# First layer of a two-layer token mixer: the product taken from raw transposed input with centred weights, the inverse root applied at eviction, the rotation done token by token and transposed afterwards

**Profiler page.** The page is one execution under the profiler, slowest core; times in us unless marked ns, Lnnn a source line. Parts: engine busy times, 40 slices in busy tenths (PEclk is TensorE's granted clock), DMA queues, the critical chain, the costliest instruction groups (busy, mean ns, idle before and its releaser), DMA issues.

```text
span 146.8 us, 3059 instructions; the slowest of 8 cores (144.7 to 146.8 us)
## 1 busy us (share of the span) xinstructions
PE 111.8 (76%) x990; PEld 85.5 (58%) x990; DVE 119.0 (81%) x636; ACT 75.1 (51%) x152; POOL 76.0 (52%) x145
## 2 busy tenths in 40 slices
PE   0799879975999998989799999706000995979983
PEld 0797427725957748567679954206000995856972
DVE  0688796998698596998359489999999999899670
ACT  4007973616577664646710444470998020999601
POOL 3235696699979997559908268664101531200000
PEclk9999999997899999999999999995555555799689
DMA  3999980000000000000000000000000000000101
GB/s 115 245 317 310 326 297 4 4 0 0 2 2 0 4 0 0 0 2 0 0 4 0 0 2 0 0 0 2 0 0 0 7 4 4 0 0 0 40 4 36
DMA packets 2175, 6.37 MB, mean 43 GB/s; under 512 B 240, under 2 KB 624, under 8 KB 1776
## 3 DMA queue, kind: packets, MB, share of 16 engines
q1 hardware_dynamic: 2016, 6.11, 13.3%
q10 hardware_dynamic: 144, 0.07, 0.2%
HBM read 5.92 MB, written 0.26 MB: 42 GB/s over the span
## 4 chain that ended last, share of the span: by engine, by line
DVE 38%; PE 31%; POOL 19%; ACT 4%; issue 3%; DMA 3%; DVEq 0%; POOLq 0%; ACTq 0%
DVE bidx L1037 7%; POOL rs L718 6%; PE low_bank L338 5%; POOL pin L749 4%; POOL nm L716 4%; DVE eprod L1071 4%; DVE best L1030 3%; DVE posu L1052 3%; DVE X L1101 3%; POOL gcos L756 3%; PE low_bank L327 3%; DMA small<-small_w 3%; DVE rot L932 2%; PE pair_bank L291 2%; PE pair_bank L292 2%
## 5 line engine op out<-in xcount | busy, mean ns | idle before, releaser
L536 ACT ACTIVATE xn<-x_sb,sh,rs 128x128 f32<-128x128 f32 x28 | 11.6, 484 | 9.6 <-POOL sh L719 8.9
L718 POOL TENSOR_TENSOR rs<-ve,half_pow 128x4 f32<-128x4 f32 (+1 forms) x16 | 15.9, 995 | 0.0
L526 ACT ACTIVATE xn<-x_sb,sh,rs 128x128 f32<-128x128 f32 x28 | 11.6, 485 | 8.3 <-DVE sh L880 8.2
L458 PE MATMUL pair_bank<-Yw,X 128*128 128x16 f16 x128 | 6.9, 172 | 11.5 <-DVE X L1101 11.5
L948 DVE TENSOR_TENSOR_SCAN state<-decay,pin 128x512 f32<-128x512 f32 x8 | 9.8, 1225 | 5.7 <-POOL pin L749 5.7
L327 PEld LDWEIGHTS low_bank<-xn 128*128 128x128 f32 x64 | 8.6, 208 | 9.2 <-ACT xn L536 8.3
L458 PEld LDWEIGHTS pair_bank<-Yw,X 128*128 128x128 f16 x128 | 6.8, 100 | 11.9 <-DVE X L1101 11.8
L327 PE MATMUL low_bank<-xn 128*128 128x129 f32 x64 | 10.1, 304 | 4.4 <-ACT xn L536 3.6
L304 PE MATMUL out_bank<-scan_sb,gcos 128*128 128x128 f32 x60 | 11.9, 280 | 1.9 <-POOL gcos L756 1.9
L892 DVE BATCH_NORM_STATS2 st<-x_sb 128x6 f32<-128x128 f32 x60 | 12.9, 278 | 0.2
L756 POOL TENSOR_TENSOR gcos<-state,table 128x512 f32<-128x512 f32 x8 | 10.7, 1334 | 4.4 <-DVE state L948 4.4
(11 more groups left out here) (216 smaller groups left out, 330.5 us busy)
## 6 DMA issues: line engine op xcount, KB each, us to landing
x_sb<-x SPq DMA_DIRECT2D x8, 256.0 KB, 6.6
key_sb<-key_w SPq DMA_DIRECT2D x1, 1296.0 KB, 11.1
wq_sb<-query_w SPq DMA_DIRECT2D x1, 1024.0 KB, 13.8
expert_sb<-expert_w SPq DMA_DIRECT2D x1, 1024.0 KB, 16.6
scan_sb<-scan_w SPq DMA_DIRECT2D x1, 320.0 KB, 5.5
out_dram<-bias SPq DMA_DIRECT2D x2, 128.0 KB, 1.7
small<-small_w ACTq DMA_DIRECT2D x1, 65.0 KB, 3.9
```

The costliest lines, as they stand in the source:

```text
L458: pe.matmul(o, hot(m, t), Yw[:, m, t, 0, :], start=True, stop=False)
L718: chain.wait(chain.done(pool.tensor_tensor(rs[:, g, c], ve[:, g, c], half_pow[:, c], ALU.pow)))
```

**Starting point.**

| | before |
|---|---|
| time, median of 3 runs | 148.79 us (148.58 to 149.46) |
| the profiled execution: its own time / span of its slowest core | 148.62 us / 146.8 us |
| busy over the span: PE, PE weight loads | 111.8 us (76%), 85.5 us (58%) |
| busy over the span: DVE, ACT, POOL | 119.0 us (81%), 75.1 us (51%), 76.0 us (52%) |
| 0 to 16 us (start): PE, DVE, ACT, POOL busy | 11.24, 9.51, 5.87, 6.38 us |
| 16 to 40 us (groups, 24 us): PE, DVE, ACT, POOL busy | 19.34, 20.54, 12.98, 20.04 us |
| 40 to 63 us (groups, 23 us): PE, DVE, ACT, POOL busy | 22.09, 19.30, 15.74, 18.92 us |
| 63 to 75 us (end of the first layer): PE, DVE, ACT, POOL busy | 10.52, 8.15, 5.98, 9.32 us |
| chain that ended last, by engine | DVE 38%, PE 31%, POOL 19%, ACT 4% |

**Computes.**

```python
x = x + attn(layernorm(x))         # first layer, per group of 512 tokens
x = x + ffn(layernorm(x))          # second layer: product-key experts, BatchNorm over all tokens

def attn(x):                       # F = 64 frequencies, D = 128
    decay = sigmoid(x @ W_decay + b_decay)            # 512 x 64
    rot = cos(freqs * 0.1) + 1j * sin(freqs * 0.1)
    s = x @ W_spec                                    # 512 x 128
    u = s[..., :64] + 1j * s[..., 64:]
    h_t = (decay_t * rot) * h_(t-1) + u_t             # scan over the 512 tokens
    return concat(h.real, h.imag) @ W_out
```

**Modification.** A second copy of the input comes over the DMA, already transposed (channels x tokens, 2 MB more). The weights of spectrum and decay are centred once on the chip (multiplied by I - 1/128), so that the product of the raw transposed input needs no mean. The product now has the tokens on the partitions: four products of 128 tokens x 256 columns (spectrum, decay twice). The inverse root of each token is then a factor per partition, which ACT applies as it evicts the product from PSUM (`scaled`). The rotation is done in this layout (DVE: both cosine products and one sine product; POOL: the other sine product and the sum), with tables of 256 elements a partition where there were 512; then PE transposes the rotated input into PSUM, where the scan reads it, and the decays into PSUM, where ACT takes the sigmoid. The transposes of the normalised input, their copy to SBUF and the exchanged product are gone. The roots of the two layer norms, three or four groups apart, are taken in one operation on 8 columns; ACT adds the eps and negates the mean, which POOL did. The identity matrix is made on the chip. In the last group DVE makes half of `gcos`, and the statistics' small steps are on DVE.

```diff
--- before.py
+++ after.py
...
@@ -209,7 +211,8 @@
             wg = gelu
-        tp1, us, dec_p, out_p, aux_p, gram_p, own_p = bank[2], pair_bank, bank[3], bank[4], bank[5], bank[6], bank[7]
+        spec_p = [bank[c // 2][:, c % 2 * IN_W:(c % 2 + 1) * IN_W] for c in range(TILES)]
...
@@ -271,8 +278,7 @@
             def _(sp):
                 for g in range(GROUPS):
                     sp.dma_start(x_sb[:, g, :], x[g]).then_inc(x_in[g], 16)
-                    if g == 1:
-                        sp.dma_start(scan_sb[:, :], scan_w).then_inc(scan_in, 16)
+                    sp.dma_start(xT_sb[:, g, :], xT[g]).then_inc(xT_in[g], 16)
                 sp.dma_start(key_sb[:, :], key_w).then_inc(key_in, 16)
...
                 def spectrum(g):
-                    pe.wait_ge(xn1T_done, g + 1)
-                    after(pe, rotated, g)
-                    pe.matmul(us[:, 0:SEQ], wspec, xn1T[:, g % 2, :], start=True, stop=True)
-                    pe.matmul(us[:, SEQ:2 * SEQ], wswap, xn1T[:, g % 2, :], start=True, stop=True).then_inc(spec_mm, 1)
+                    pe.wait_ge(xT_in[g], 16)
+                    after(pe, scaled_act, g)
+                    if g == 1:
+                        pe.wait_ge(scaled_dve, 1)
+                    for c in range(TILES):
+                        m = pe.matmul(spec_p[c], xT_sb[:, g, c * P:(c + 1) * P], wc[:, :], start=True, stop=True)
+                        if c % HALF == HALF - 1:
+                            m.then_inc(spec_mm, 1)
...
+                def decays_transposed(g):
+                    pe.wait_ge(scaled_act, g + 1)
+                    if g == 0:
+                        pe.wait_ge(scaled_dve, 1)
                     after(pe, decay_done, g)
-                    pe.matmul(dec_p, wdec, xn1T[:, g % 2, :], start=True, stop=True).then_inc(decay_mm, 1)
+                    for c in range(TILES):
+                        m = pe.transpose(dec_p[:, c * P:(c + 1) * P], scaled[:, g % 2, c, 2 * F:], ident[:, :])
+                    m.then_inc(dec_mm, 1)
+                def tables_transposed():
+                    pe.wait_ge(tables, 1)
+                    for c in range(TILES):
+                        t = slice(c * P, (c + 1) * P)
+                        pe.transpose(aux_p[:, t], cosines[:, c, :, :].rearrange("p r f -> p (r f)"), ident[:, :])
+                        m = pe.transpose(own_p[:, t], sines[:, c, :, :].rearrange("p r f -> p (r f)"), ident[:, :])
+                    m.then_inc(table_mm, 1)
+                def inputs_transposed(g):
+                    pe.wait_ge(pin_done, g + 1)
+                    after(pe, scanned, g)
+                    for c in range(TILES):
+                        m = pe.transpose(pin_p[:, c * P:(c + 1) * P], pin[:, g % 2, c * P:(c + 1) * P], ident[:, :])
...
@@ -301,19 +336,12 @@
                     for c in range(TILES):
                         t = slice(c * P, (c + 1) * P)
                         o = last_p if g == LAST and c >= HALF else out_p
+                        if g == LAST and c == HALF:
+                            pe.wait_ge(gcos_dve, 1)
                         pe.matmul(o[:, t], gcos[:, g % 2, t], wout, start=True, stop=False)
                         m = pe.matmul(o[:, t], gsin[:, g % 2, t], woutsw, start=False, stop=True)
                         if c == TILES - 1 or (g == LAST and c == HALF - 1):
                             m.then_inc(out_mm, 1)
-                def transposed(g):
-                    pe.wait_ge(xn1_done, g + 1)
-                    if g <= 1:
-                        pe.wait_ge(xn1_dve, g + 1)
-                    after(pe, xn1T_done, g)
-                    for c in range(TILES):
-                        m = pe.transpose(tp1[:, c * P:(c + 1) * P], xn1[:, g % 2, c * P:(c + 1) * P], ident)
-                    m.then_inc(xn1_mm, 1)
...
+                    pe.matmul(aux_p[:, 0:P], ident[:, :], ident[:, :], start=True, stop=True)
                 pe.wait_ge(scan_in, 16)
-                for s in range(1, GROUPS + 1):
-                    spectrum(s - 1)
-                    if s >= 4:
-                        second_moments(s - 4)
-                    if s == 4:
+                pe.wait_ge(centre_done, 1)
+                pe.matmul(dec_p[:, 0:IN_W], centre[:, :], w_in, start=True, stop=True).then_inc(centre_mm, 1)
+                pe.wait_ge(wc_done, 1)
+                spectrum(0)
+                for s in range(GROUPS):
+                    if s >= 1:
+                        scan_out(s - 1)
+                    decays_transposed(s)
+                    if s == 0:
+                        tables_transposed()
+                    inputs_transposed(s)
+                    if s + 1 < GROUPS:
+                        spectrum(s + 1)
+                    if s >= 3:
+                        second_moments(s - 3)
+                    if s == 3:
                         for c in range(TILES):
-                            m = pe.transpose(own_p[:, c * P:(c + 1) * P], xn2[:, 0, c, 0:D], ident)
+                            m = pe.transpose(own_p[:, c * P:(c + 1) * P], xn2[:, 0, c, 0:D], ident[:, :])
                         m.then_inc(own_mm, 1)
-                    if s < GROUPS:
-                        transposed(s)
-                    if s >= 2:
-                        scan_out(s - 2)
                 pe.wait_ge(expert_in, 16)
                 pe.wait_ge(own_done, 1)
-                pe.wait_ge(xn1T_done, GROUPS)
                 hidden(0)
                 scan_out(LAST)
-                pe.wait_ge(rotated, GROUPS)
+                pe.wait_ge(scanned, GROUPS)
+                pe.wait_ge(scaled_act, GROUPS)
                 for l in range(1, EARLY):
                     hidden(l)
                 for g in range(LAST - 2, GROUPS):
...
             def _(act):
-                def normalise1(g):
-                    act.wait_ge(rstd1, g + 1)
-                    after(act, xn1_mm, g - 1)
-                    for c in range(HALF if g <= 1 else TILES):
-                        ins = act.activation(xn1[:, g % 2, c * P:(c + 1) * P], tile(g, c), ACT.Identity,
-                                             scale=rs1[:, g, c:c + 1], bias=sh1[:, g, c:c + 1])
-                    ins.then_inc(xn1_done, 1)
+                def with_eps(k):
+                    act.wait_ge(stats, k - FIRST + 1)
+                    lo, hi = (0 if k < GROUPS else TILES), (2 * TILES if k >= TILES else TILES)
+                    if k >= TILES:
+                        act.activation(nm[:, k, :], mv[:, k, TILES:, 0], ACT.Copy, scale=-1.0)
+                    act.activation(ve[:, k, lo:hi], mv[:, k, lo:hi, 1], ACT.Identity, bias=eps_row[:, 0:1]).then_inc(ready, 1)
+                def scale_spectrum(g):
+                    act.wait_ge(rooted, g + 1)
+                    after(act, rotated, g - 1)
+                    after(act, pin_done, g - 1)
+                    after(act, dec_mm, g - 1)
+                    for c in range(HALF if g == 0 else TILES):
+                        if c % HALF == 0:
+                            act.wait_ge(spec_mm, 2 * g + c // HALF + 1)
+                        ins = act.activation(scaled[:, g % 2, c, :], spec_p[c], ACT.Copy, scale=rs[:, g, c:c + 1])
+                    ins.then_inc(scaled_act, 1)
...
                 def decays(g):
-                    act.wait_ge(decay_mm, g + 1)
+                    act.wait_ge(dec_mm, g + 1)
                     after(act, scanned, g - 1)
                     act.activation(decay[:, g % 2, :], dec_p, ACT.Sigmoid, bias=bdec).then_inc(decay_done, 1)
-                def keep_transposed(g):
-                    act.wait_ge(xn1_mm, g + 1)
-                    after(act, decay_mm, g - 1)
-                    act.copy(xn1T[:, g % 2, :], tp1).then_inc(xn1T_done, 1)
...
@@ -553,39 +590,45 @@
                 act.dma_start(small[:, :], small_w).then_inc(small_in, 16)
+                act.dma_start(scan_sb[:, :], scan_w).then_inc(scan_in, 16)
                 act.wait_ge(pool_consts, 1)
                 act.activation(warm[:, 0:1], eps_row[:, 0:1], ACT.Sin)
-                normalise1(0)
+                act.wait_ge(centre_mm, 1)
+                act.copy(wc[:, :], dec_p[:, 0:IN_W]).then_inc(wc_done, 1)
+                scale_spectrum(0)
                 act.wait_ge(table_step, TABLE_STEPS)
-                act.activation(ph[:, 3, :], ph[:, 2, :], ACT.Abs).then_inc(distances, 1)
-                keep_transposed(0)
-                act.activation(table[:, 1, :], ph[:, 2, :], ACT.Sin, scale=sgn[:, 0:1])
+                act.activation(ph[:, 3, :, :], ph[:, 2, :, :], ACT.Abs).then_inc(distances, 1)
+                act.activation(sines[:, :, 0, :], ph[:, 2, :, :], ACT.Sin, scale=TWO_PI)
+                act.activation(sines[:, :, 1, :], ph[:, 2, :, :], ACT.Sin, scale=-TWO_PI)
                 act.wait_ge(distances, 1)
-                act.activation(table[:, 0, :], ph[:, 3, :], ACT.Sin, scale=-TWO_PI, bias=quarter[:, 0:1]).then_inc(tables, 1)
-                normalise1(1)
```

(207 more changed lines are left out.)

157 lines of the change are left out of this document (70 added, 87 removed).

**Estimate beforehand.** The prediction took order and handovers to bind the first layer, with no engine full. Its sum was 148.8 - 1.5 (start) - 1.0 (groups) - 2.2 (end) = 144.1 us; it predicted 144.3 us, range 141.3 to 148.6.

**After the run.** Run time went up by 2.8%.

The change made the kernel slower: 153.36 us (152.94 to 153.75) against 149.12 us before, ratio 1.028 with a 95% interval of 1.023 to 1.033. The forecast was 144.3 us. The profiled execution took 152.94 us, its slowest core spans 151.2 us.

A forecast was written before the change was run, and what follows sets the result against it.

The forecast's parts named there:

- 1.0 us less was forecast: First layer, steps between scans: at 6.2 us a group with queueing, 1 us less over seven groups.
- No engine is full, order and handovers bind: First layer, eight groups 6.33 us apart on average: no engine full, with DVE, PE and POOL all near their limit.
- The round over cosine product, output product, residual, statistics and scan: First layer, loop over gcos, output product, residual, statistics and scan: claimed to stay near 6.1 us.
- the 6.2 us that the forecast took: First layer, time per group with queueing, above the two loops put at 5.8 us and near 6.1 us.
- The new round product, eviction, rotation, sum, transposes: First layer, new loop: PE transposes group s's input before starting the product of group s+1; 5.8 us with handovers.
- First scan 1.5 us earlier: Start of the first layer: first group's normalising, transposing and copying leave the path, tables halve; scan at about 17 us.
- End of the layer 2.2 us shorter: Last scan's end to last normalisation: 7.7 us falls to about 5.5 us by halving gcos and taking older roots earlier.
- The strongest way to slower: First layer: in-order PE, ACT, DVE lock the longer round; group 7.2 us, time about 151 us; slower by over 1%: 0.14.
- the forecast's sum: Whole kernel: start, groups and end taken off 148.8 us give 144.1 us, with the second layer unchanged.

**Why the prediction was wrong.**

**The main cause of the outcome: DVE and POOL exclude each other, and the change put them side by side on the way that binds.** After the scan of a group both turn the states back, POOL with the cosine, DVE with the sine, each reading two operands from SBUF. Before the change POOL mostly came to its cosine product late, since a root of 1.03 us stood ahead of it, and DVE's sine product ran in 0.66 us beside that root. Two groups of the kernel before (POOL's `gcos` and `rs`, the root; DVE's `gsin`):

```profile
24.72 1.27 POOL L756 TENSOR_TENSOR gcos<-state,table 128x512 f32<-128x512 f32 x1 [1.34 <-DVE state L948]
24.82 1.70 DVE L955 TENSOR_TENSOR gsin<-state,table 128x512 f32<-128x512 f32 x1
...
38.39 1.03 POOL L718 TENSOR_TENSOR rs<-ve,half_pow 128x4 f32<-128x4 f32 x1
38.59 0.66 DVE L955 TENSOR_TENSOR gsin<-state,table 128x512 f32<-128x512 f32 x1
39.66 1.27 POOL L756 TENSOR_TENSOR gcos<-state,table 128x512 f32<-128x512 f32 x1
```

The change freed POOL. Its cosine product now starts at the scan's end, DVE's is held until POOL's is done and takes 1.44 to 1.71 us instead of 0.66 us, and the output product on PE, which needs both, starts 0.55 us later. Every group pays it; in the first one it is POOL's product that is held (1.82 us). With the sine table read from PSUM and nothing else altered, DVE's product took 0.65 us, the step between scans fell from 6.77 to 6.2 us, and the kernel took 149.70 us and not 153.36 us, equal to the kernel before (ratio 1.003, 0.999 to 1.007).

The Trainium skill, page "SBUF — State Buffer", section "Who interferes with whom", says that a DVE instruction with two SBUF inputs contends with a GpSimd instruction that reads SBUF. The section "SBUF: two separate sides" of that page adds that whichever of the two starts first has the shared ports for its whole instruction. For the products this case's traces agree, in both directions (DVE 1.44 us for 0.66 us behind POOL; POOL 1.78 us for 1.27 us behind DVE). For the roots they do not: in the rows above DVE's product began 0.20 us into POOL's root, which also reads two operands from SBUF, and neither was longer for it, on all eight cores.

How the 8.5 us between forecast and result at the end of the first layer divide: 2.05 us up to the first scan, 5.4 us in the seven steps between scans (1.0 us less was forecast, 4.4 us more was measured), 1.1 us in the end. The table in PSUM gives back 3.2 us of the steps and 0.5 us of the end. Most of the rest of the loss in the steps lies in the first one.

Point by point:

- **"No engine is full, order and handovers bind" held only in part.** Busy sums explain nothing here: DVE's share was 81% before and 82% after. But after the change DVE shows no idle time from the second scan to the fifth (26.07 to 46.38 us), and 1.3 us of each 6.77 us are waits for POOL inside its two products.
- **The round over cosine product, output product, residual, statistics and scan "stays near 6.1 us": this is the step that failed.** It left out that DVE's sine product now starts inside POOL's cosine product. Measured: 6.77 us, from the second scan on, in every group and on every core; without the exclusion in DVE's sine product 6.21 to 6.27 us, close to the 6.2 us that the forecast took. The rows that warned were in the trace before: one of eight sine products took 1.70 us, beside a POOL cosine product that began 0.1 us ahead of it (first two rows above); their mean of 807 ns hides it. And the last cosine product, which the forecast itself took at 1.78 us where the others took 1.27 us, had begun 0.05 us behind DVE's sine product.
- **The order matters too, but how much was not settled.** Before, the residual of a group stood ahead of the second scan after its own in DVE's queue, now ahead of the next one, so the round is closed once a group. The attempt to loosen it by moves in three queues (156.63 us) closed another round, of 7.13 us, and tells nothing of the size. With the table in PSUM DVE waits 0.65 us for the output product in the late groups and the step stays 6.21 us, so the round binds there; this is read from the trace, and no run opened that round alone.
- **The new round product, eviction, rotation, sum, transposes was put at 5.8 us, and that was too short.** With the table in PSUM it measures 6.25 us and is what the chain of waits follows in the earlier groups, so it would hold the step there even if the other round were shorter. The term that was too small is DVE's rotation: forecast 1.0 us, measured 1.57 us, 0.5 us of it a wait for POOL's sine product. The transposes took 0.66 us where 0.45 us was taken.
- **"First scan 1.5 us earlier": it came 0.55 us later, and the step to the second scan grew by 2.84 us.** Two things were left out. POOL's queue had a root of 1.45 us ahead of the first sine product, which was ready (1.02 us without the wait for a DVE product that had begun 0.15 us ahead of it). With that root behind the sum, in a run that also had the table in PSUM and idle products, the layer ended 1.65 us earlier than those two account for (6.55 us less 3.5 and 1.4 us). About 1.1 us of this is there at the first scan, the place of the root; the other 0.5 us is POOL's first cosine product, no longer held. No run moved the root alone. And PE's 3.1 us hole ahead of the first transposes let the granted clock fall to the lower level on seven of eight cores; 18 idle products kept it at 1.00 and took 1.4 us off the time. Drawing the product of the second group into the hole took nothing off (153.65 us), because the next hole was 3.28 us long and the clock fell there.
- **"End of the layer 2.2 us shorter": 1.1 us measured.** The queue of four roots on POOL went, as forecast. But DVE's last sine product was held by POOL here too (1.16 us), and behind it DVE makes half of the cosine product, and later the small steps of the statistics. With the table in PSUM the end is another 0.5 us shorter. What the remaining 0.6 us are, no run separates.
- **The strongest way to slower was named with nearly the right size and the wrong cause, so that its size is luck.** It had a group at 7.2 us and the time at 151 us; measured were 6.9 us in the mean of seven steps and 153.4 us. It was said to come from a longer round locked behind PE's other work; it came from two engines that exclude each other, and from the start.

With the table in PSUM, the idle products and the root moved, the same design took 145.71 us, 1.6% under the kernel before (148.58 us beside it). That is 2.9 us of the 4.7 us that the forecast's sum took off (148.8 to 144.1 us; it then said 144.3 us). Three places where the change as made gave time away were missed: the exclusion, the clock and the root. In that run the first scan comes 0.95 us earlier than before the change where 1.5 us was forecast, the seven steps take 0.2 us less where 1.0 us was, and the end 1.6 us less where 2.2 us was.

**What to carry to other kernels.**

When a change frees an engine, ask which instruction it will now start together with. For DVE and POOL look at each pair that becomes ready at the same moment, and count the operands that DVE takes from SBUF: one of them in PSUM, if it lies there anyway, took the wait away here. Look at the trace for which POOL instructions hold DVE; the roots did not. A mean over eight instances hides this; look at the longest one and at what the other engine did then.

A move that fills a hole on PE can move the hole, and the fall of the clock with it; check the granted clock of the whole stretch. And work that stands ahead of an instruction in DVE's queue may be filling another engine's time: behind it, it costs its full length.

**What the runs showed of the hardware.**

- Which engine pays is settled by less than a tenth of a microsecond. Before, POOL's product 0.1 us ahead of DVE's made DVE pay (1.70 us). After the change DVE's product began 0.37 us behind POOL's and was held for 0.78 us. Where the two began within 0.05 us of each other, POOL paid: 1.78 us instead of 1.27 us with the moved queues (DVE 0.05 us ahead), and 1.82 us in the first group after the change, though POOL's record starts 0.04 us ahead of DVE's there.
- A root on POOL that came first did not hold DVE: before, DVE's sine product began 0.20 us (in some groups 0.05 us) into a root of 1.03 us and took 0.66 to 0.69 us. A root that came second was held: 1.45 us instead of 1.02 us behind a DVE product that had begun 0.15 us ahead of it.
- The scan seems to hold POOL as well. Before, it read decay and input from SBUF, and a POOL product with a constant on 4 columns, issued during it, took 1.17 us instead of 0.23 us. After the change the scan reads one operand from PSUM, and a POOL product of two operands on 4 columns, begun inside the scan of 46.38 us, took its usual 0.20 us:

```profile
34.41 0.23 POOL L716 TENSOR_SCALAR nm<-mv 128x4 f32<-128x4 f32 x1
...
37.26 1.17 POOL L716 TENSOR_SCALAR nm<-mv 128x4 f32<-128x4 f32 x1
```

```profile
47.20 0.20 POOL L764 TENSOR_TENSOR sh<-nm,rs 128x4 f32<-128x4 f32 x1
```

  The first two rows are of the kernel before, the third is of the one after. No run changed this alone.
- The inverse roots on POOL cost by instruction and by column: 0.70 us for 2 columns, 1.02 us for 4, 1.65 us for 8, where nothing held them, so that one root on 8 columns saves 0.39 us against two on 4.
- The granted clock differed between cores that ran the same program on the same hole: after 3.15 us of idle PE it fell on seven cores, after 3.13 us on the eighth it stayed at 1.00.
